# A mixture-of-experts feed-forward on one core: all eight experts for every row, or the two chosen ones on rows sorted by expert

## The chip, the core and the metric

The kernel runs on one core of a Trainium2 chip. The metric is the device time of one execution in microseconds (us). The kernel before has a median of 1144.69 us over three runs (1144.63 to 1145.36).

## What is computed

The input becomes 32 batches of 256 rows with 512 values (a token mix), then one layer of attention and one mixture of experts follow, each on a layer-normalised input and each added to its input.

```python
h = token_mix(...)                                   # (32, 256, 512)
# attention over the 512 positions of each batch, from n = layernorm(h)
scores = einsum('bci,bcj->bij', n, n); h = h + einsum('bij,bcj->bci', softmax(scores), n)
# experts: E = 8, FF = 128, top 2, from y = layernorm(h), row by row (8192 rows of 512)
top_scores, selected = top_k(y @ router_w.T, 2); weight = softmax(top_scores)
x1 = y_bf16 @ w1[e]; x3 = y_bf16 @ w3[e]             # 512 -> 128, for the two selected experts
h = h + sum over the two of weight * ((silu(x1) * x3) @ w2[e])   # 128 -> 512
```

## The kernel before

**Stages.** `build_tables` makes tables of powers on VectorE, ScalarE and GpSimd (TensorE idle). `mix_tokens` multiplies them with the input on TensorE and leaves all of h in SBUF. `tower` (L505) does attention and experts. One batch is 256 rows, two tiles c = 0, 1 of 128 partitions.

**The pipeline of the tower.** `run` (L571) calls `step(t, u, v, a)` on every engine: in one step batch t has its attention, u = t - 1 its router and the up half of its experts, v = t - 2 the rest of its experts and its output, and a = t + 1 is loaded, turned and normalised. 35 steps in all, the middle ones in a hardware loop. Within a step each engine's instructions stand in a fixed order written out by hand at the end of its block; semaphores hold them back where data is missing, and an engine never passes a waiting instruction.

**Attention.** TensorE makes four score tiles (`scores`, L670 to L672, three products of a high and a low half each), VectorE the row maximum (`row_max`, L946), ScalarE the exponential (`exp`, L840), VectorE the division, TensorE transposes it (`turn_probs`, helper at L64), ScalarE and VectorE split it into halves (`probs_hi` L850, `probs_lo` L959), and `context` (L704 to L706) multiplies with the normalised rows. `add_context` (L1012) adds to h, `moments` (L939, L942) take mean and variance, GpSimd makes scale and shift (`norm`, L625 to L630), ScalarE writes `whole` and the high half (`normalise`, L868). Two of the eight PSUM banks (A) serve all of it.

**Experts.** All eight are computed for all rows. The rows y are turned (`turn_y`), copied (`copy_yt`), and go as stationary operand through `router` (L742) and `up` (L758): 32 matmuls of 128x512 a batch, with the eight experts' w1 and w3 as moving operand, kept in SBUF as bf16 from the start. ScalarE takes Silu (L855), VectorE multiplies with x3 and with the gate of each expert (`hidden`, L999; the gate is 0 for six of eight). `turn_hidden` and `copy_hidden` (L1007) transpose the product, `down` (L779) is 16 matmuls of 128x512, which sum over the experts in PSUM, and `result` (L1016) adds the sum to h.

**Transfers.** SyncE issues those of the inputs (L114 to L120), of c (L72), one of h per step (L593) and two output stores (L598), each behind a wait on `result_ready`. GpSimd issues the weight loads once (L611, L642).

## Time and profile before

| | |
|---|---|
| Median of three runs | 1144.69 us |
| The profiled execution | 1145.49 us |
| Its span, first to last instruction | 1143.7 us |
| TensorE busy | 1000.6 us, 87% |
| VectorE busy | 933.1 us, 82% |
| ScalarE busy | 730.1 us, 64% |
| GpSimd busy | 422.5 us, 37% |
| Mean granted TensorE clock | 0.992 of full speed |
| DMA | 45.19 MB, mean 40 GB/s |

Durations are those of the profiled execution. Matmuls are pipelined, so the time from one start to the next is shorter than the duration that a row gives. Issuing a DMA, waiting and register work do not count as busy; SyncE does nothing else, so it has no share in the table.

### The profile page before, as it was taken

The numbers are of one execution on the slowest core, as the hardware profiler recorded it, in microseconds if no ns is written. First come the engines' busy times: TensorE is split into PE (matmuls) and PEld (weight loads), VectorE is DVE, ScalarE is ACT, GpSimd is POOL, SyncE is SP. The second block draws the span as 40 slices with busy tenths as digits, with TensorE's granted clock in tenths as the row PEclk, the third lists the DMA queues.
The fourth block names the chain that finished last, engine by engine and source line by source line (L and its number), as shares of the span: only waits on it lengthen the run. The fifth ranks groups of instructions, "written<-read, shape, count | busy, mean of one in ns | idle before, by whom it ended". The sixth has DMA issues, their size and how long they took to land.

```text
span 1143.7 us, 22893 instructions
## 1 busy us (share of the span) xinstructions
PE 1000.6 (87%) x6818; PEld 603.9 (53%) x6912; DVE 933.1 (82%) x2359; ACT 730.1 (64%) x1191; POOL 422.5 (37%) x618
## 2 busy tenths in 40 slices
PE   0006999948999999999999999999999999999997
PEld 0005899824555555555555555555555555555553
DVE  8998999845888887888888888888888888888875
ACT  5403666645666666767777767676677667666753
POOL 1675666563333333333333333333333333333321
PEclk9999999979999999999999999999999999999999
DMA  1001222191010001110000001100000000000001
GB/s 33 0 0 38 64 65 66 43 119 28 29 38 37 37 37 46 48 44 37 37 37 37 37 37 42 41 37 37 37 37 37 37 37 37 37 37 37 37 22 44
DMA packets 34417, 45.19 MB, mean 40 GB/s; under 512 B 12640, under 2 KB 22240, under 8 KB 34400
## 3 DMA queue, kind: packets, MB, share of 16 engines
q1 hardware_dynamic: 24912, 41.84, 10.1%
q0 software_dynamic: 9488, 3.15, 2.5%
q8 instruction: 8, 0.13, 0.1%
q14 instruction: 9, 0.07, 0.0%
HBM read 15.09 MB, written 16.78 MB: 28 GB/s over the span
## 4 chain that ended last, share of the span: by engine, by line
PE 54%; ACT 8%; issue 8%; DVE 6%; POOL 4%; POOLq 0%; ACTq 0%; DVEq 0%
PE bank L64 12%; PE bank L758 10%; PE bank L704 5%; PE bank L779 5%; PE bank L705 5%; PE bank L706 5%; PE bank L670 4%; PE bank L671 4%; PE bank L672 4%; ACT yt L845 3%; ACT x_hi L868 2%; DVE stats L939 2%; ACT p_hi L850 2%; POOL scale L627 2%; PE bank L742 1%
## 5 line engine op out<-in xcount | busy, mean ns | idle before, releaser
L758 PE MATMUL bank<-up,yt 128*128 128x512 bf16 x961 | 232.9, 379 | 3.4
L625 POOL TENSOR_SCALAR scale<-moments 128x1 f32<-128x1 f32 x128 | 28.5, 223 | 524.9 <-DVE moments L942 522.0
L492 PE MATMUL mix<-p,q 128*128 128x128 f32 x512 | 103.8, 285 | 102.6 <-DVE q L449 102.6
L758 PEld LDWEIGHTS bank<-up,yt 128*128 128x128 f16 x1024 | 98.8, 98 | 100.0 <-DVE hidden L999 0.6
L999 DVE SCALAR_TENSOR_TENSOR hidden<-bank,gates,silu 128x128 bf16<-128x128 f32 x512 | 140.7, 343 | 1.6 <-ACT silu L855 1.5
L492 PEld LDWEIGHTS mix<-p,q 128*128 128x128 f32 x512 | 79.2, 195 | 108.0 <-issue 107.9
L850 ACT ACTIVATE p_hi<-bank 128x512 f16<-128x512 f32 x128 | 76.1, 595 | 83.3 <-PE bank L64 79.3
L779 PE MATMUL bank<-down,hidden_t 128*128 128x512 bf16 x481 | 114.6, 379 | 3.4 <-DVE hidden_t L1007 1.7
L855 ACT ACTIVATE silu<-bank 128x512 f32<-128x512 f32 x128 | 76.4, 597 | 55.8 <-PE bank L758 55.5
L959 DVE TENSOR_TENSOR p_lo<-bank,p_hi 128x512 f16<-128x512 f32 x128 | 88.2, 689 | 18.2 <-ACT p_hi L850 17.1
L704 PE MATMUL bank<-p_hi,xt_hi 128*128 128x512 f16 x256 | 98.3, 384 | 2.8 <-ACT x_hi L868 0.5
L492 PE MATMUL mix<-p,q_part 128*128 128x128 f32 x512 | 100.6, 279 | 0.0
L670 PE MATMUL bank<-x_hi 128*128 128x512 f16 x256 | 97.9, 382 | 2.2 <-ACT probs L840 1.2
L840 ACT ACTIVATE probs<-bank,neg_max 128x512 f32<-128x512 f32 x128 | 86.8, 680 | 18.8 <-DVE neg_max L946 18.8
L705 PE MATMUL bank<-p_lo,xt_hi 128*128 128x512 f16 x256 | 98.0, 383 | 0.0
L706 PE MATMUL bank<-p_hi,xt_lo 128*128 128x512 f16 x256 | 98.0, 383 | 0.0
L671 PE MATMUL bank<-x_lo,x_hi 128*128 128x512 f16 x256 | 97.5, 381 | 0.0
L672 PE MATMUL bank<-x_hi,x_lo 128*128 128x512 f16 x256 | 97.3, 380 | 0.0
L946 DVE TENSOR_REDUCE neg_max<-bank 128x1 f32<-128x512 f32 x128 | 87.8, 686 | 10.8 <-PE bank L672 9.7
L415 ACT ACTIVATE h_t<-mix 128x512 f32 (+1 forms) x64 | 69.7, 1089 | 41.0 <-PE mix L492 41.0
L1012 DVE TENSOR_TENSOR h_t<-bank,h_t 128x512 f32 (+1 forms) x64 | 43.9, 686 | 59.9 <-PE bank L706 59.9
L868 ACT ACTIVATE whole<-h_t,shift,scale 128x512 f32 (+1 forms) x64 | 52.1, 815 | 59.2 <-POOL shift L630 58.0
(152 smaller groups left out, 2213.2 us busy)
## 6 DMA issues: line engine op xcount, KB each, us to landing
out<-h_t SPq DMA_DIRECT2D x64, 256.0 KB, 2.0
h<-h_t SPq DMA_DIRECT2D x31, 512.0 KB, 2.9
c<-in_c SPq DMA_DIRECT2D x128, 64.0 KB, 2.2
up<-in_w POOLq DMA_DIRECT2D x16, 128.0 KB, 4.4
down<-in_w POOLq DMA_DIRECT2D x1, 1024.0 KB, 10.3
h_t<-in_log_dt SPq DMA_DIRECT2D x1, 128.0 KB, 3.2
h_t<-in_w_imag SPq DMA_DIRECT2D x2, 64.0 KB, 2.7
h_t<-in_log_w_real SPq DMA_DIRECT2D x2, 64.0 KB, 2.5
```

The source lines that it names most:

```text
L64: return nc.tensor.matmul(out, in_, ident, is_transpose=True, start=start, stop=stop, skip_group_check=True)
L492: last = nc.tensor.matmul(PS[2 * p + s][:, h * P:(h + 1) * P], W[term][s][:, h, :, :].rearrange("p a1 a0 -> p (a1 a0)"), W["p"][p][:, :, s ...
L670: mm(bank, hi[:, rows], hi, start=(c == 0), stop=False)
L671: mm(bank, hi[:, rows], lo, start=False, stop=False)
L672: last = mm(bank, lo[:, rows], hi, start=False, stop=(c == HC - 1))
L704: mm(A[c][:], hi, W["p_hi"][:, j, :], start=(j == 0), stop=False)
L705: mm(A[c][:], hi, W["p_lo"][:, j, :], start=False, stop=False)
L706: last = mm(A[c][:], lo, W["p_hi"][:, j, :], start=False, stop=(j == LC - 1))
L758: last = mm(F[2 * half + w][:], W["yt"][:, c, 0, k, :], W["up"][:, k, half, w, :], start=(k == 0), stop=(k == LC - 1))
L779: last = mm(O_BANK[:], W["hidden_t"][:, c, e, :], W["down"][:, e, :], start=(e == 0), stop=(e == E - 1))
L850: S.activation(W["p_hi"][:, :, i * P:(i + 1) * P], A[i // 3][:].rearrange("j (k i) -> j k i", k=LC), ACT.Copy).then_inc(p_hi_ready, 1)
L999: last = V.scalar_tensor_tensor(out=W["hidden"][:, c, half * HALF + e, :], in0=F[2 * half + 1][:, e * P:(e + 1) * P], scalar=W["gates"][:, ...
```

## The change

Each row is sent through its two chosen experts alone. Four batches (`CHUNK`) form a chunk of 1024 rows with 2048 picks. `choose` and `rank` (a triangular matrix of ones on TensorE) give each pick its place behind the earlier picks of the same expert; `put` books it, and GpSimd scatters the row (`scatter`, four indirect transfers a batch) to that place in a DRAM table `sorted_y`, which has a region for every expert. After the chunk's last batch `make_table` derives, for 24 blocks of 128 rows, which expert a block belongs to and where it starts; some blocks lie past the rows in use. In the next chunk every step computes six blocks, in two parts of three: SyncE reads the block numbers into registers, loads the expert's w1, w3 and w2 (384 KB) and the block's rows, transposed by the DMA in four tiles of 128x128, and TensorE multiplies with the weights as stationary operand (48 passes of 128 columns), so that the hidden values come out turned. Tanh replaces Silu (x (tanh(x/2) + 1), the half being in the weights' norm). Each block's routed rows go from PSUM to a tile `routed` (two buffers) and by a store to `sorted_r` in DRAM. One chunk later GpSimd gathers the two picks of each row (`take`, four indirect transfers a batch) and VectorE adds them with their weights (`result`).

The pipeline is now chunk K by step i, with u = 4K + i: batch u + 2 is a, u + 1 is t, u is routed, chunk K - 1 has its experts, and batch u - 8 its result: 42 steps. At the start ScalarE's queue fills both DRAM tables with zeros, in 44 transfers of up to 1 MB. The experts' weights are put as bf16 in a DRAM table `experts` by 17 transfers from GpSimd's queue instead of in SBUF.

```diff
+CHUNK = 4
+FILL = 8
+PARTS = 2
+def fills(rows):
+    step = FILL * P
+    return [(first, min(step, rows - first) // P) for first in range(0, rows, step)]
 ...
         def _(act):
             S = nc.scalar
+            act.wait_ge(nothing_set, 1)
+            for table, nothing in (("sorted_y", T["nothing"][:]), ("sorted_r", T["nothing"][:].bitcast(BF16))):
+                rows, width = D[table].shape
+                for first, count in fills(rows):
+                    act.dma_start(D[table][first:first + count * P, :].rearrange("(p n) l -> p n l", p=P),
+                                  nothing.unsqueeze(1).to_broadcast([P, count, width])).then_inc(filled[table], DMA)
             act.wait_ge(inputs_here, 5 * DMA)
 ...
+def sorted_shape(B, HC, E):
+    tokens = CHUNK * HC * P
+    full = 2 * tokens // P + E - 1
+    per_step = -(-full // (CHUNK * PARTS)) * PARTS
+    blocks = CHUNK * per_step
+    return tokens, blocks, E * tokens + blocks * P
 ...
+        def at(K, i):
+            have = lambda b, end: b if not isinstance(b, int) or 0 <= b < end else None
+            u = K * CHUNK + i
+            step(i, have(u + 2, B), have(u + 1, B), have(u, B), have(K - 1, CHUNKS), have(u - 2 * CHUNK, B), K - 2)
 ...
         @block.sync
+            def step(i, a, t, u, kb, o, ko):
                 if a is not None and not (isinstance(a, int) and a == 0):
                     sp.wait_ge(x_turned, HC * a)
                     sp.dma_start(W["h"][:], T["h_t"][:, bass.ds(a, 1), :, :].rearrange("a o m h -> a (o m) h"))\
                         .then_inc(h_here, DMA)
+                if kb is not None:
+                    n = kb * CHUNK + i
+                    if i == 0:
+                        sp.wait_ge(table_ready, kb + 1)
+                        for p in range(2):
+                            sp.wait_ge(scattered[p], (kb + 1) * (CHUNK // 2 * PICKS * DMA))
+                    where = [sp.value_load(W["where"][0:1, i * STEP_BLOCKS + j:i * STEP_BLOCKS + j + 1],
+                                           min_val=0, max_val=2 * ROWS - P) for j in range(STEP_BLOCKS)]
+                    whose = [sp.value_load(W["whose"][0:1, i * STEP_BLOCKS + j:i * STEP_BLOCKS + j + 1],
+                                           min_val=0, max_val=E - 1) for j in range(STEP_BLOCKS)]
+                    for g in range(PARTS):
+                        wait(sp, down_ready, STEP_BLOCKS * n - STEP_BLOCKS + (g + 1) * THIRD)
+                        for j in range(THIRD):
+                            sp.dma_start(W["experts"][:, g, j, :],
+                                         D["experts"][bass.ds(whose[g * THIRD + j], 1), :, :].rearrange("o p n -> (o p) n"))\
+                                .then_inc(block_here[g], DMA)
+                            for k in range(LC):
+                                sp.dma_start_transpose(
+                                    W["block_yt"][:, g, j, k, :],
+                                    D["sorted_y"][bass.ds(where[g * THIRD + j], P), k * P:(k + 1) * P])\
+                                    .then_inc(block_here[g], DMA)
+                if o is not None:
+                    for c in range(HC):
+                        sp.wait_ge(result_ready, HC * o + c + 1)
+                        sp.dma_start(out[bass.ds(o, 1), c * P:(c + 1) * P, :].rearrange("o p l -> (o p) l"),
+                                     row(o, c)).then_inc(stored, DMA)
+                if kb is not None:
+                    for j in range(STEP_BLOCKS):
+                        sp.wait_ge(routed_ready, n * STEP_BLOCKS + j + 1)
+                        sp.dma_start(D["sorted_r"][bass.ds(where[j], P), :], W["routed"][:, j % 2, :])\
+                            .then_inc(routed_stored[j % 2], DMA)
 ...
         @block.gpsimd, in take() and in scatter(), each for c in range(HC), k in range(2):
+                            pool.indirect_dma_start(
+                                out=W["taken"][:, c, k, :], out_offset=None, in_=D["sorted_r"][:, :],
+                                in_offset=bass.IndirectOffsetOnAxis(ap=W["taken_from"][:, 2 * c + k:2 * c + k + 1], axis=0))\
+                                .then_inc(taken_here, DMA)
+                            pool.indirect_dma_start(
+                                out=D["sorted_y"][:, :], in_=W["y_hi"][:, i % 2, c, :], in_offset=None,
+                                out_offset=bass.IndirectOffsetOnAxis(
+                                    ap=W["put_at"][:, i % 2, 2 * c + k:2 * c + k + 1], axis=0))\
+                                .then_inc(scattered[i % 2], DMA)
 ...
         @block.tensor
+                def up(g):
+                    n = PARTS * (kb * CHUNK + i) + g
+                    pe.wait_ge(block_here[g], (kb * CHUNK + i + 1) * LOADS)
+                    wait(pe, hidden_ready, n)
+                    for j in range(THIRD):
+                        for w in range(2):
+                            for k in range(LC):
+                                last = mm(F[w][:, j * P:(j + 1) * P], expert(g * THIRD + j, (w * LC + k) * FF, FF),
+                                          W["block_yt"][:, g, j, k, :], start=(k == 0), stop=(k == LC - 1))
                     last.then_inc(up_ready, 1)
+                def down(j):
+                    n = kb * CHUNK + i
+                    pe.wait_ge(hidden_ready, PARTS * n + j // THIRD + 1)
+                    wait(pe, routed_ready, STEP_BLOCKS * n + j - 1)
+                    mm(O[j % 2][:], W["hidden"][:, j // THIRD, j % THIRD, :], expert(j, 2 * LC * FF, L),
+                       start=True, stop=True).then_inc(down_ready, 1)
+                # order: scores(0), scores(1), turn_y(0), turn_probs(0), router(0), turn_y(1), scores(2), turn_probs(1),
+                # router(1), scores(3), turn_probs(2), up(0), rank, turn_h(0), turn_probs(3), turn_h(1), up(1), down(0),
+                # down(1), context(0), down(2), down(3), context(1), down(4), turn_x hi, down(5), turn_x lo
 ...
         @block.scalar
+                def tanh(g):
+                    act.wait_ge(up_ready, n + 1)
+                    SC.activation(W["tanh"][:], F[0][:, 0:THIRD * P], ACT.Tanh, scale=0.5).then_inc(tanh_ready, 1)
+                def keep_routed(j):
+                    n = kb * CHUNK + i
+                    act.wait_ge(down_ready, STEP_BLOCKS * n + j + 1)
+                    wait(act, routed_stored[j % 2], (STEP_BLOCKS // 2 * n + j // 2) * DMA)
+                    SC.activation(W["routed"][:, j % 2, :], O[j % 2][:], ACT.Copy).then_inc(routed_ready, 1)
+                # order behind gap_exp: tanh(0), normalise x 0, probs_hi(3), keep_h(0), normalise x 1, keep_h(1), tanh(1),
+                # keep_routed(0) to (3), normalise_y(0), keep_routed(4), copy_xt_lo, keep_routed(5), normalise_y(1)
 ...
         @block.vector
+                def hidden(g):
+                    dve.wait_ge(tanh_ready, n + 1)
+                    V.scalar_tensor_tensor(out=W["tanh"][:], in0=W["tanh"][:], scalar=1.0, in1=F[0][:, 0:THIRD * P],
+                                           op0=ALU.add, op1=ALU.mult).then_inc(gate_ready, 1)
+                    dve.wait_ge(gate_ready, n + 1)
+                    wait(dve, down_ready, (n - PARTS + 1) * THIRD)
+                    V.tensor_tensor(W["hidden"][:, g, :, :].rearrange("p j n -> p (j n)"), F[1][:, 0:THIRD * P], W["tanh"][:],
+                                    ALU.mult).then_inc(hidden_ready, 1)
+                def result(k):
+                    for c in range(HC):
+                        if k == 0:
+                            dve.wait_ge(taken_here, (o + 1) * (PICKS * DMA))
+                        else:
+                            dve.wait_ge(first_added, HC * o + c + 1)
+                        V.scalar_tensor_tensor(out=row(o, c), in0=W["taken"][:, c, k, :],
+                                               scalar=W["taken_weight"][:, 2 * c + k:2 * c + k + 1], in1=row(o, c),
+                                               op0=ALU.mult, op1=ALU.add).then_inc((first_added, result_ready)[k], 1)
+                # order behind divide(3): hidden(0), moments x 0, probs_lo(3), moments x 1, put, hidden(1), result(0),
+                # add_context(0), moments y 0, result(1), add_context(1), moments y 1, copy_xt_hi, make_table (i = 3)
```

## Rows read from the trace of the kernel before

**Rows 1.** Page, table of engines: busy us, share of the span, instructions.
```profile
PE 1000.6 (87%) x6818; PEld 603.9 (53%) x6912; DVE 933.1 (82%) x2359; ACT 730.1 (64%) x1191; POOL 422.5 (37%) x618
```
**Rows 2.** Busy time by stretch: window, length, engines, then granted clock, DMA share, GB/s.
```profile
150.00:205.00 55.00, 52.17 (x437) 49.60 (x437) 50.13 (x69) 37.17 (x55) 35.89 (x28) 1.00 0.22 64
...
290.00:590.00 300.00, 295.76 (x1982) 164.91 (x2014) 247.11 (x709) 208.76 (x350) 94.46 (x175) 1.00 0.09 36
```
**Rows 3.** Chain of waits in order of time: start us, us, what.
```profile
485.12 1.73 PE bank L758 x8
...
512.61 1.73 PE bank L758 x8
```
**Rows 4.** Timeline of TensorE, first score matmul of the first and second attention step.
```profile
240.27 0.63 PE L670 MATMUL bank<-x_hi 128*128 128x512 f16 x1
...
268.18 0.39 PE L670 MATMUL bank<-x_hi 128*128 128x512 f16 x1 [1.05 <-DVE xt_hi L1020]
```
**Rows 5.** Busy time by stretch: the first attention step, and one full step.
```profile
240.27:268.18 27.91, 19.71 (x91) 9.04 (x89) 13.79 (x27) 13.21 (x23) 16.22 (x27) 0.84 0.98 123
480.85:508.33 27.48, 27.13 (x181) 15.10 (x184) 22.72 (x66) 19.14 (x33) 8.75 (x17) 1.00 0.10 38
```
**Rows 6.** Timeline of TensorE: eight transposes, and what starts behind them.
```profile
484.51 0.61 PE L64 MATMUL bank<-ident,x_hi 128*128 128x128 f16 x8
484.96 1.89 PE L758 MATMUL bank<-up,yt 128*128 128x512 bf16 x8
```
**Rows 7.** Costliest groups in ten steps (317.9 to 592.8): busy us, mean ns, idle before.
```profile
L999 DVE SCALAR_TENSOR_TENSOR hidden<-bank,gates,silu 128x128 bf16<-128x128 f32 x160 | 43.9, 343 | 0.0
...
L855 ACT ACTIVATE silu<-bank 128x512 f32<-128x512 f32 x40 | 23.9, 597 | 14.9 <-PE bank L758 14.7
L850 ACT ACTIVATE p_hi<-bank 128x512 f16<-128x512 f32 x40 | 23.8, 595 | 25.8 <-PE bank L64 24.4
...
L1016 DVE TENSOR_TENSOR h_t<-bank,h_t 128x512 f32 x20 | 13.8, 688 | 0.0
L1007 DVE COPY hidden_t<-bank 128x1024 bf16<-128x1024 bf16 x20 | 13.6, 680 | 0.0
...
L883 ACT ACT_TABLE_LOAD x10 | 12.8, 1283 | 0.2
L855 ACT ACT_TABLE_LOAD x10 | 12.8, 1283 | 0.2
```
**Rows 8.** Page, DMA queues, and DMA issues (KB each, median us to landing).
```profile
q0 software_dynamic: 9488, 3.15, 2.5%
...
out<-h_t SPq DMA_DIRECT2D x64, 256.0 KB, 2.0
...
c<-in_c SPq DMA_DIRECT2D x128, 64.0 KB, 2.2
up<-in_w POOLq DMA_DIRECT2D x16, 128.0 KB, 4.4
```
**Rows 9.** Instructions by tile: duration ns min/median/max of one DMA issue or register move.
```profile
L72 SPq DMA_DIRECT2D c<-in_c x128: 468/545/597, 4.4 to 216.1; - x128
L72 SPq MOVE c<-in_c x120: 29/29/38, 94.9 to 216.1; - x120
...
L593 SPq DMA_DIRECT2D h<-h_t x31: 486/497/542, 230.5 to 1061.4; - x31
...
L598 SPq DMA_DIRECT2D out<-h_t x64: 338/344/374, 300.9 to 1141.3; - x64
...
L118 SPq DMA_DIRECT2D h_t<-in_w_imag x2: 596/605/614, 1.2 to 2.5; - x2
...
L611 POOL DMA_DIRECT2D up<-in_w x16: 750/808/997, 231.6 to 249.0; - x16
```
**Rows 10.** Timelines of ScalarE and VectorE at the start: start us, us.
```profile
5.86 0.42 ACT L277 ACTIVATE h_t<-h_t 128x256 f32<-128x256 f32 x1 [3.85 <-DMA router_t<-in_router_t]
...
12.98 0.43 DVE L206 SCALAR_TENSOR_TENSOR h_t<-h_t 128x256 f32<-128x256 f32 x1
```
**Rows 11.** Timeline of SyncE at the start: eight c loads.
```profile
4.37 4.99 SPq L72 DMA_DIRECT2D c<-in_c  x8
```

More of the change, by code:

```diff
@@ L429, in _ @@
             store(GROUPS - 1, 1)
+            for table in ("sorted_y", "sorted_r"):
+                act.wait_ge(filled[table], len(fills(D[table].shape[0])) * DMA)
         @block.vector
@@ L512, in tower @@
     L = D["w1"].shape[1]
+    FF = D["w1"].shape[2]
     M = L // FINE
@@ L641, in step @@
                         load_ups(ups[FIRST_UPS:])
-                        pool.dma_start(W["down"][:], D["w2"].rearrange("e f d -> f e d")).then_inc(weights_here, DMA)
+                        pool.dma_start(D["experts"][:, :, 2 * LC * FF:], D["w2"]).then_inc(weights_here, DMA)
+                        route_constants()
+                if u is not None:
+                    scatter()
                 if t is not None:
@@ L1061, in step @@
                 if u is not None:
-                    hidden(u, 0, 0)
-                    hidden(u, 0, 1)
+                    put()
+                if kb is not None:
+                    hidden(1)
+                if o is not None:
+                    result(0)
                 if t is not None:
@@ L1073, in step @@
                     copy_xt_hi()
-                if u is not None:
-                    hidden(u, 1, 0)
-                    copy_hidden(u, 0)
-                if u is not None:
-                    assert gates.count == GATE_STEPS
+                if u is not None and i == CHUNK - 1:
+                    make_table(kb + 1 if kb is not None else 0)
             run(dve, step)
```

515 lines of the change are left out of this document (309 added, 206 removed).

## The prediction

> **What bounds the kernel now.** I read the engine table of the page first: TensorE is busy 87% of the span, VectorE 82%, SyncE not at all since it only issues transfers [rows 1]. The average hides three stages, so the table of busy time by stretch comes next. Up to about 229 us the tables and the token mix run, which the change touches only at their start. From then on one batch passes per step, and in the 300 us from 290 TensorE is busy 295.8 us at full clock, VectorE 247.1, ScalarE 208.8, GpSimd 94.5, and the DMA engines 9% [rows 2]. The chain of waits shows the same group of eight up matmuls at 485.12 and at 512.61: a step is 27.49 us [rows 3]. So TensorE sets the step now and nearly nothing waits in it.
>
> How long would a step be if TensorE had less to do? The first attention step has no expert work at all, and from its first score matmul to that of the next it takes 27.9 us [rows 4]. The clock was lower there (matmuls at 0.63 instead of 0.38 us, mean clock 0.84), and TensorE was busy 19.7 us [rows 4, 5]; at full clock at most some 4.5 us of that go. The chain scores, maximum, exponential, division, transposes, context, normalisation is thus some 24 us long by itself. An estimate, but it says that the step cannot fall far below 24 us however light the experts become.
>
> **What the change takes off.** An up matmul of 512 columns passes in 0.216 us (eight in 1.73) [rows 3]; a 128-column pass with its own weight load in 0.056 (eight transposes in 0.45) [rows 6]. Per step TensorE loses 32 up and 16 down matmuls at 0.216 and 16 transposes at 0.056, 11.3 us; it gets 48 up passes at 0.056, 6 down at 0.216 and 5 rank matmuls, 4.3 us. So 7.0 us go, from 27.1 to 20 of work. VectorE loses 16 gate products (4.4 us), two copies, two results and the gate sums, about 8.5, and gets four products of 384 columns, four weighted additions of 512 at up to 0.69 and some fifteen small operations, about 7.5: it stays near 22. ScalarE loses four Silu and two table loads of 1.28 and gets two Tanh and six copies at 0.60: near 19 [rows 7]. GpSimd gets eight indirect transfers; the trace has none, and by its own plain ones at 0.81 us that is 6.5 us on 8.7 [rows 5, 9]. None of these engines is the new bound.
>
> **What the change adds: a ring through SyncE's queue.** SyncE now issues per step 1 load of h, 12 register loads, 6 weight loads, 24 transposing loads, 2 output stores and 6 stores of routed blocks, in this order and one behind another. The issue itself takes SyncE 0.344 us for an output store, 0.497 for h, 0.545 for a c load, 0.59 to 0.61 for the first loads, and 0.029 for a register move beside each [rows 9]. Weight loads and routed stores are nearest to the output store: 0.373 with the move. A transposing load has no row: below 0.373, above 0.634 (the longest issue and a move); I take the middle, 0.50, since it is dynamic like the first and reads short runs like the c loads. A register load from SBUF has no row either: below the 0.029 of a move, above the longest issue, 0.6; I take 0.3.
>
> The order makes a ring of it. The weight and transposing loads of step n+1 stand behind the routed stores of step n, and those stand behind the output stores, which wait for result(1) on VectorE, which is queued behind add_context(0), so behind context(0) on TensorE, which stands behind up(1), which waits for the last transposing load of step n. Nothing of step n+1 can be fetched ahead. Once round:
>
> - last routed store and h: 0.87. Register loads 12 x 0.3 = 3.6. Weight loads 6 x 0.373 = 2.2. Transposes 24 x 0.50 = 12.0. Landing of the last: 2.2 for c loads alone, 4.4 for the small up loads [rows 8]; 3.0.
> - Then up(1) 1.35, two downs 0.43, context(0) 2.6; add_context(0) 0.7, moments 1.0, result(1) 1.4 on VectorE; two output stores 0.74 and the first routed store 0.37. keep_routed(2) waits until that store has landed (2.0 by the output stores [rows 8]), takes 0.6; its store 0.37, landing 2.0 again before keep_routed(4), 0.6; copy_xt_lo 1.0; keep_routed(5) 0.6. Together 16.
>
> Behind the waiting instructions stand others: rank, turn_h and turn_probs(3) behind up(0) on TensorE, normalise_y and copy_xt_lo behind keep_routed(2) on ScalarE, so the attention of the step is dragged along and cannot catch up. Two additions I count at nothing: the scatter, which has the ring's length until its rows are read, and make_table, some fourteen small VectorE operations once in four steps beside ScalarE's last copies; without that cover it is 3 us eight times, 24.
>
> The sum is 37.7 us a step against 27.49. Lower ends (0.029 a register load, 0.373 a transpose, landing 2.0, tail 14.5): 28.9. Upper ends (0.6, 0.634, 4.8, 17): 47.3. Even the lower end is longer than the step of before, and TensorE's 7 us are no longer on the path. The four first expert steps have no results to store (tail 10, 31.7 us), the last four no attention (32).
>
> Of SyncE's register load only the Trainium skill has a price. Its page "DMA: Bandwidth & Descriptors", section "Latency and other measured facts", gives a floor of about 600 ns for a load of a tensor into registers. By that the twelve would be 7.2 us and the time some 115 us above my sum; no run here shows it.
>
> **The ends of the pipeline.** ScalarE must issue 44 fills of 1 MB before its first exponential. At 0.50 each (0.344 to 0.605) that is 22 us from 0.9. VectorE wants that exponential's result at 13.0, where it has it now since ScalarE starts it at 5.86 [rows 10]: the tables come 10.3 us later (3.5 to 15), and everything up to the tower with them. Before, 32 steps followed the first; now there are four attention steps without experts (25 us: the chain of 24 and some routing), 4 at 31.7, 24 at 37.7, 4 at 32, and four that only gather and add: four indirect issues 3.2, landing about 3.5, four additions 2.8, serial because the buffer is single: 9.5 each.
>
> Sum against the profiled execution, 1145.49 us (1.8 outside the span of 1143.7, and 0.8 above the median of 1144.69): 268.2 to the second score step [rows 4] + 10.3 + 100 + 126.8 + 904.8 + 128 + 38 + 2.7 for the last store + 1.8 = **1581 us**; I say 1580. With the lower ends (attention 24, both short kinds 24) 1290, with the upper ones 1900.
>
> **Rivals.**
>
> 1. *Faster: the attention chain is the bound.* If SyncE's issues were nearly free, the step would be the 24 us of the chain and the end steps 14: 268 + 3.5 + 96 + 24 x 24 + 96 + 56 + 40 + 2 = 1138. For it: TensorE does lose 7 us. Against it: with everything else at its lower end a transposing load would have to issue in under 0.17 us, half the shortest issue in the trace. The Trainium skill speaks for it: the same page, "Issuing engines are not separate DMA queues", calls the time a sequencer needs to start a DMA usually small relative to the DMA. Here an output store costs 0.344 us of issue beside 2.0 to land [rows 8, 9], so the trace agrees for one transfer and not for 42 in a row. 0.10, of which 0.02 within the bound of no change.
> 2. *The fills block ScalarE.* They are 46 MB. The c loads, runs of 1 KB too, moved 64 GB/s at a DMA share of 0.22 [rows 2], 291 at full share: 158 us. If ScalarE's queue takes only a few such transfers before it stalls, its first exponential comes near 150 instead of 23, and the time is some 1710. Eight small loads in a row at an even 0.62 each show no stall, but they are 64 KB each [rows 11]. 0.20.
> 3. *The transposed data is slow, not its issue.* A packet of GpSimd's queue took 48 ns of one engine (9488 in 2.5% of 16 engines' span) [rows 8]. At 128 packets a tile, 24 tiles are 9.3 us, hidden under 12 us of issue. At four packets a row they are 37, each half of the loads takes 18.5, the step some 61: 2300. Nothing in the trace shows a transposing transfer. 0.10.
>
> **Chances.** The ring 0.60, rivals 0.10, 0.20, 0.10. Some 0.2% tell a change from none here. Slower 0.90, same 0.02, faster 0.08. Range 1290 to 1850: rival 1 lies below it, rival 3 and the ring's highest ends above, rival 2 in it.
>
> **What would show it.** In the trace after: SyncE issuing back to back for some 18 us a step and then waiting for result_ready and routed_ready; TensorE idle before up(0) and up(1) with a transposing load or a weight load as releaser; TensorE's busy share near 20 in 38; a step length near 38 that is the same in steps with little else. Steps of 24 with SyncE idle most of the time would prove the ring wrong; the first ScalarE activation far past 25 us would show rival 2; DMA engines busy all step rival 3.

## The result and the profile after

The changed kernel takes 2517.24 us (median of 4 runs, 2512.64 to 2518.83) against 1145.03 us: 2.1975 times as long, 95% interval 2.1937 to 2.2013. The direction was forecast, the size was not: 1580 was said, and 2517 lies far outside 1290 to 1850.

The page after, table of engines, against [rows 1]; then two lines of its chain of waits (shares of the span):

```profile
PE 990.1 (39%) x6752; PEld 661.4 (26%) x6752; DVE 912.6 (36%) x2144; ACT 693.1 (28%) x1224; POOL 706.6 (28%) x946
...
SPq 48%; PE 10%; issue 10%; DMA 7%; DVE 6%; ACT 3%; POOL 2%; ACTq 0%; DVEq 0%; POOLq 0%
SPq L685 35%; SPq L671 4%; SPq L681 4%; DMA sorted_r<-routed 4%; PE bank L920 3%; SPq L673 3%; DMA block_yt<-sorted_y 3%; DVE h_t L1233 2%; ACT routed L1012 2%; PE bank L851 1%; PE bank L852 1%; PE bank L853 1%; PE bank L928 1%; DVE stats L1104 1%; PE bank L67 1%
```

No engine is busy 40% of the time, and 48% of the chain is SPq: SyncE issuing transfers and reading registers, which no busy share counts. L685 alone, the transposing loads, is 35%.

Busy time by stretch after (columns as in [rows 2, 5]): the start, 500 us of the tower, and one full step:

```profile
0.00:100.00 100.00, 0.00 (x0) 0.00 (x0) 8.52 (x25) 0.00 (x0) 2.94 (x16) 1.00 1.01 340
...
500.00:1000.00 500.00, 219.56 (x1497) 140.87 (x1494) 176.89 (x489) 149.33 (x276) 132.21 (x201) 0.72 0.29 89
1183.80:1245.28 61.48, 25.71 (x180) 16.49 (x179) 21.21 (x56) 17.79 (x33) 17.97 (x27) 0.72 0.31 98
```

Two things make it long. For its first 100 us the kernel does hardly anything but move data, at 340 GB/s; and a full step is 61.48 us, of which TensorE works 25.7, at a granted clock of 0.72 where it had 1.00.

The timeline of SyncE through that step shows where it goes (start us, us; register instructions are not listed):

```profile
1183.80 1.01 SPq L692 DMA_DIRECT2D out<-h_t  x2
1185.00 6.70 SPq L697 DMA_DIRECT2D sorted_r<-routed  x6
1191.93 0.55 SPq L661 DMA_DIRECT2D h<-h_t  x1
1199.91 0.37 SPq L681 DMA_DIRECT2D experts<-experts_b  x1
1200.41 4.95 SPq L685 DMA_TRANSPOSE block_yt<-sorted_y  x4
...
1228.90 0.44 SPq L681 DMA_DIRECT2D experts<-experts_b  x1
1229.47 4.92 SPq L685 DMA_TRANSPOSE block_yt<-sorted_y  x4
1245.28 1.01 SPq L692 DMA_DIRECT2D out<-h_t  x2
```

From the load of h at 1191.93 to the first weight load at 1199.91 stand the twelve register loads. Then six blocks of loads run back to back until 1234.39, and from there SyncE waits for result(0) until 1245.28. The lines by tile give the price of each instruction (ns min/median/max), against [rows 9]:

```profile
L671 SPq TENSOR_LOAD <-where x192: 260/268/849, 527.0 to 2412.5; - x192
L671 SPq FUSED_REGOPS  x192: 147/147/178, 527.5 to 2412.8; - x192
...
L681 SPq DMA_DIRECT2D experts<-experts_b x192: 341/440/453, 534.5 to 2444.8; - x192
...
L685 SPq DMA_TRANSPOSE block_yt<-sorted_y x768: 1094/1149/1982, 535.0 to 2449.2; - x192
...
L697 SPq DMA_DIRECT2D sorted_r<-routed x192: 332/332/421, 574.3 to 2464.7; - x192
```

TensorE's side of the same step, from its timeline: both up groups wait for the transposing loads.

```profile
1218.49 2.74 PE L920 MATMUL bank<-block_yt,experts 128*128 128x128 f16 x24 [17.40 <-DMA block_yt<-sorted_y]
...
1235.67 2.74 PE L920 MATMUL bank<-block_yt,experts 128*128 128x128 f16 x24 [6.16 <-DMA block_yt<-sorted_y]
```

ScalarE's timeline at the start answers to [rows 10]: its first exponential, at 5.86 before, starts at 131.92, behind 44 fills.

```profile
1.23 62.03 ACTq L290 DMA_DIRECT2D sorted_y<-nothing  x22
63.29 67.30 ACTq L290 DMA_DIRECT2D sorted_r<-nothing  x22
130.63 1.28 ACT L293 ACT_TABLE_LOAD   x1 [130.63 <-issue]
131.92 0.42 ACT L293 ACTIVATE h_t<-h_t 128x256 f32<-128x256 f32 x1
```

The last view of this kernel is its page's list of DMA issues (KB each, us to landing), against [rows 8]:

```profile
experts<-experts_b SPq DMA_DIRECT2D x192, 384.0 KB, 3.2
sorted_r<-routed SPq DMA_DIRECT2D x192, 128.0 KB, 1.7
...
block_yt<-sorted_y SPq DMA_TRANSPOSE x768, 2.3
```

### The profile page after: what moved, and what is told of

The parts are those of the page before. It is cut to its first block, busy times and chain, and to the rows that moved or that the text cites. A ratio compares the mean times of both kernels' runs of the same rounds, so it can differ in the third digit from the quotient of the medians.

```text
span 2511.0 us, 26598 instructions
## 1 busy us (share of the span) xinstructions
PE 990.1 (39%) x6752; PEld 661.4 (26%) x6752; DVE 912.6 (36%) x2144; ACT 693.1 (28%) x1224; POOL 706.6 (28%) x946
## 4 chain that ended last, share of the span: by engine, by line
SPq 48%; PE 10%; issue 10%; DMA 7%; DVE 6%; ACT 3%; POOL 2%; ACTq 0%; DVEq 0%; POOLq 0%
SPq L685 35%; SPq L671 4%; SPq L681 4%; DMA sorted_r<-routed 4%; PE bank L920 3%; SPq L673 3%; DMA block_yt<-sorted_y 3%; DVE h_t L1233 2%; ACT routed L1012 2%; PE bank L851 1%; PE bank L852 1%; PE bank L853 1%; PE bank L928 1%; DVE stats L1104 1%; PE bank L67 1%
## 5 line engine op out<-in xcount | busy, mean ns | idle before, releaser
L920 PE MATMUL bank<-block_yt,experts 128*128 128x128 f16 x1536 | 175.3, 313 | 812.1 <-DMA block_yt<-sorted_y 812.1
L920 PEld LDWEIGHTS bank<-block_yt,experts 128*128 128x128 bf16 x1536 | 158.5, 147 | 832.3 <-issue 455.1
L1216 DVE SCALAR_TENSOR_TENSOR tanh<-tanh,bank 128x384 f32<-128x384 f32 x64 | 35.5, 554 | 894.0 <-ACT tanh L1006 894.0
L1006 ACT ACTIVATE tanh<-bank 128x384 f32<-128x384 f32 x64 | 31.4, 491 | 814.7 <-PE bank L920 814.7
L1012 ACT ACTIVATE routed<-bank 128x512 bf16<-128x512 f32 x192 | 107.1, 595 | 243.2 <-DMA sorted_r<-routed 234.2
L767 POOL DMA_INDIRECT sorted_y<-y_hi,put_at x128 | 127.7, 997 | 78.8 <-DVE put_at L1183 44.5
L757 POOL DMA_INDIRECT taken<-sorted_r,taken_from x128 | 126.8, 991 | 60.0 <-issue 32.5
L67 PE MATMUL bank<-ident,h 128*128 128x128 f32 x248 | 66.2, 420 | 166.6 <-DVE p_lo L1124 166.6
L928 PE MATMUL bank<-experts,hidden 128*128 128x512 bf16 x192 | 81.8, 485 | 116.3 <-ACT routed L1012 115.7
L67 PE MATMUL bank<-ident,probs 128*128 128x128 f32 x512 | 93.8, 314 | 81.7 <-DVE probs L1118 67.5
L1026 ACT ACTIVATE whole<-bank,shift,scale 128x512 f32<-128x512 f32 x64 | 49.8, 778 | 254.7 <-POOL shift L742 254.7
```

The source lines that it names most:

```text
L67: return nc.tensor.matmul(out, in_, ident, is_transpose=True, start=start, stop=stop, skip_group_check=True)
L757: pool.indirect_dma_start(out=W["taken"][:, c, k, :], out_offset=None, in_=D["sorted_r"][:, :], in_offset=bass.IndirectOffsetOnAxis(ap=W[" ...
L767: pool.indirect_dma_start(out=D["sorted_y"][:, :], in_=W["y_hi"][:, i % 2, c, :], in_offset=None, out_offset=bass.IndirectOffsetOnAxis(ap= ...
L920: last = mm(F[w][:, j * P:(j + 1) * P], expert(g * THIRD + j, (w * LC + k) * FF, FF), W["block_yt"][:, g, j, k, :], start=(k == 0), stop=( ...
L928: mm(O[j % 2][:], W["hidden"][:, j // THIRD, j % THIRD, :], expert(j, 2 * LC * FF, L), start=True, stop=True).then_inc(down_ready, 1)
L1012: SC.activation(W["routed"][:, j % 2, :], O[j % 2][:], ACT.Copy).then_inc(routed_ready, 1)
```

## The experiments

The runs form two ladders. One starts at the changed kernel and makes its expert part lighter, the other takes the expert part out and looks at what routing alone has done to the attention. A step is the mean over eight steps of the loop, from one load of h to the eighth behind it; for e13, e15 and e16 over four; which steps are taken moves it by up to 0.5 us. Ratios are to the kernel before, with their 95% intervals.

| run | edit | us | ratio | step |
|---|---|---|---|---|
| after | | 2517.2 | 2.1975 (2.1937 to 2.2013) | 62.1 |
| e1 | plain loads in place of transposing ones | 2062.3 | 1.8021 (1.7985 to 1.8058) | 49.1 |
| e2 | one plain load per block | 1973.1 | 1.7241 (1.7207 to 1.7276) | 46.8 |
| e5 | one load per part | 1846.4 | 1.6134 (1.6102 to 1.6166) | 42.4 |
| e6 | after, six routed buffers | 2424.6 | 2.1184 (2.1149 to 2.1220) | 59.3 |
| e10 | after, fills moved | 2402.7 | 2.0999 (2.0899 to 2.1098) | 62.5 |
| e17 | after, six register loads fewer | 2406.9 | 2.1016 (2.0981 to 2.1051) | 59.1 |
| e8 | e2, six buffers, output stores later | 1910.8 | 1.6700 (1.6651 to 1.6748) | 45.5 |
| e9 | e8, expert work behind the context | 1830.5 | 1.5998 (1.5933 to 1.6063) | 41.8 |
| e12 | e9, two orders restored | 1702.3 | 1.4884 (1.4859 to 1.4909) | 37.5 |
| e14 | all repairs, transposing loads kept | 2243.7 | 1.9607 (1.9575 to 1.9640) | 57.9 |
| e13 | after without the expert part | 1589.5 | 1.3895 (1.3867 to 1.3923) | 35.8 |
| e15 | e13, two orders restored | 1469.2 | 1.2844 (1.2803 to 1.2884) | 33.3 |
| e16 | e15 with filler matmuls | 1438.6 | 1.2563 (1.2538 to 1.2588) | 31.4 |
| e7 | before with fewer expert matmuls | 1134.1 | 0.9911 (0.9883 to 0.9940) | |

**The transposing loads, e1.** Each becomes a plain load of the same tile, so the transposition is left out.

```diff
-                                sp.dma_start_transpose(
+                                sp.dma_start(
                                     W["block_yt"][:, g, j, k, :],
                                     D["sorted_y"][bass.ds(where[g * THIRD + j], P), k * P:(k + 1) * P])\
```

> Each of the 24 transposing loads of a step becomes a plain load of the same 128x128 tile (same bytes, same short rows, same number, same order); the transposition is left out. Theory A, the ring through SyncE is long because a transposing load occupies SyncE for 1.24 us from start to start: a plain load with a register address should occupy it some 0.5 us, the step falls from 61.5 us by 24 x 0.74 = 18, and over 32 steps the time falls by some 570 us, to 1950 (1850 to 2050). Rival B, the data of the short rows is what is slow and the issue only shows it: no change, 2517 within 60. Rival C, most of the time sits in TensorE's lower clock: no change either, and the step stays near 61.

Measured 2062 us, 12 above the expected range: 455 less, or 14.2 us for each of 32 expert steps. The same line by tile, and the page's DMA issue:

```profile
L685 SPq DMA_DIRECT2D block_yt<-sorted_y x768: 328/333/1627, 533.0 to 1995.7; - x192
```

```profile
block_yt<-sorted_y SPq DMA_DIRECT2D x768, 32.0 KB, 2.4
```

The issue falls from 1149 to 333 ns (from 1.27 to 0.51 us from start to start), the landing stays (2.3 and 2.4 us). So the cost of a transposing load lies in its issue, not in its data. SyncE's loads of a step now take 15.7 us (1004.79 to 1020.45) instead of 34.5, 18.8 less, but the step is only 13.0 shorter; where the rest went e2 shows. The Trainium skill says of transposing DMAs on trn2 that they are as fast as regular ones ("Advanced Engine Details and Errata", section "X-Bar Transpose (TRN2)"): the landing of e1 agrees, the issue of 1.149 beside 0.333 us does not.

**Fewer loads still, e2 and e5.** e2 reads a whole block by one load (again without the transposition); e5 issues one weight load per part and nothing else after the first expert step, so it computes on stale blocks.

```diff
-                            for k in range(LC):
-                                sp.dma_start_transpose(W["block_yt"][:, g, j, k, :], ...)
+                            sp.dma_start(W["block_yt"][:, g, j, :, :].rearrange("p k n -> p (k n)"),
+                                         D["sorted_y"][bass.ds(where[g * THIRD + j], P), :])
```

> Each block's rows come by one plain load of 128 rows of 1 KB in place of four transposing loads (same bytes); the transposition is left out. Theory A: SyncE is relieved of 24 x 1.24 us and gets 6 x 0.5, the step falls by 26.8 us to some 35, the time by some 860 us, to 1660 (1560 to 1760). Rival B (bytes): no change where bytes bind; where short rows bind, as much as here but then the plain tiles of the other run must have stayed slow. Rival C: over 2300.

> The loads of a step are left out but for one weight load per part (the first expert step still loads all), so that the experts work on stale rows; register loads, routed stores, gathers and all compute stay. Theory A: what is left of the ring is 7.4 us of register loads, the landing of two loads and the tail of 16 to 18 us, a step of 28 to 31 us, time 1450 to 1560 (the stalled start of 120 us is in it). Rival C (clock or another engine holds the step): over 1700. If the chain of attention alone were the bound, 24 us a step: 1320.

Both came out far above what was expected: 1973 and 1846. Twelve loads now take 6.5 us instead of 34.5, but the step is 46.8, not the 35 expected. SyncE's timeline in e2 shows the new place of the wait:

```profile
1028.99 0.36 SPq L681 DMA_DIRECT2D experts<-experts_b  x1
...
1031.83 0.33 SPq L684 DMA_DIRECT2D block_yt<-sorted_y  x1
...
1035.15 0.33 SPq L684 DMA_DIRECT2D block_yt<-sorted_y  x1
1057.84 1.02 SPq L690 DMA_DIRECT2D out<-h_t  x2
1059.05 7.72 SPq L695 DMA_DIRECT2D sorted_r<-routed  x6
1069.83 0.53 SPq L661 DMA_DIRECT2D h<-h_t  x1
1078.18 0.37 SPq L681 DMA_DIRECT2D experts<-experts_b  x1
```

From the last load at 1035.5 SyncE waits 22 us for the results, where it waited 10.9 in the step above. TensorE's timeline has up(0) between the two:

```profile
1036.55 2.74 PE L918 MATMUL bank<-block_yt,experts 128*128 128x128 f16 x24 [6.30 <-DMA block_yt<-sorted_y]
```

The ring is the same, and its other half, the attention that stands between up(0) and result(0), had run in part beside the long issue: it is now in the open, 21 us from 1036.55 to 1057.84. The landing is in the open too. The last load of the first part is issued at 1031.83, and up(0) starts 4.7 us later; the median landing of a block's rows is 4.8 us in e2, where it was 2.3. So loads that follow each other this fast land later, which the expectation of e2 did not have.

**Single terms of the ring, e6 and e17.** Six routed buffers in place of two, so that no copy waits for a store of its own step; and constants for the six loads that say whose weights a block takes.

```diff
-                        ... D["sorted_r"][bass.ds(where[j], P), :], W["routed"][:, j % 2, :])
+                        ... D["sorted_r"][bass.ds(where[j], P), :], W["routed"][:, j, :])
-                    wait(act, routed_stored[j % 2], (STEP_BLOCKS // 2 * n + j // 2) * DMA)
+                    wait(act, routed_stored[j % 2], STEP_BLOCKS // 2 * n * DMA)
```

> The routed rows of a step go to six buffers in place of two, so that ScalarE no longer waits for a store to land within a step. Theory A, with the landing of stores as a part of the ring: keep_routed(2) to (5) no longer wait for 8 us on ScalarE, the last routed store comes some 2.8 us earlier, 28 to 32 steps of it are 80 to 90 us: 2400 to 2470. If the landing is no part of the ring, no change: 2517 within 10.

```diff
-                    whose = [sp.value_load(W["whose"][0:1, ...], min_val=0, max_val=E - 1) for j in range(STEP_BLOCKS)]
+                    whose = list(range(STEP_BLOCKS))
```

> The changed kernel with the six register loads of the blocks' experts replaced by constants (block j of a step reads the weights of expert j: which expert computes a block is changed by that); the six loads of the blocks' rows stay. The prediction took 12 register loads at 3.6 us a step. By the trace after, 12 take 7.4 us on SyncE, on the ring of stores, register loads and transposing loads: six fewer take 3.7 us from each of 32 steps, 118 us, 2400 us in all (2380 to 2420). If the register loads were beside the ring (rival), within 20 us of 2517; at the predicted price, 2460.

Both as expected, 2425 and 2407: over 32 steps 2.9 us a step for the landing of stores, 3.4 for six register loads, so 6.9 for twelve. Both stand on the ring, nearly one for one (2.8 and 3.7 were expected).

**The fills, e10.** SyncE issues the fills of sorted_y behind the first c loads, and those of sorted_r in the four steps before the first expert step.

```diff
             S = nc.scalar
-            act.wait_ge(nothing_set, 1)
-            for table, nothing in (("sorted_y", T["nothing"][:]), ("sorted_r", T["nothing"][:].bitcast(BF16))):
-                ...
```

> The 22 fills of sorted_y go to SyncE's queue while it is idle in the table stage, the 22 of sorted_r into the four attention steps without experts; nothing else changes. Theory: ScalarE's first exponential waited 117 to 120 us for the fills, and all of it comes back: 2395 to 2405. Rival: the fills only move, and the token mix or the first steps lose what the tables win: 2450 to 2520.

2402.7, 115 less, as expected. SyncE's timeline shows the same 61 us for 22 fills, now beside the tables; the first load of h is at 229.8 again, where [rows 9] have it at 230.5:

```profile
9.49 60.98 SPq L135 DMA_DIRECT2D sorted_y<-nothing  x22
94.72 121.28 SPq L81 DMA_DIRECT2D c<-in_c  x120
229.83 0.55 SPq L660 DMA_DIRECT2D h<-h_t  x1
```

**The attention chain before, e7.** The kernel before with a quarter of its up matmuls and half of its down matmuls: the rest of the experts' sums is left out.

```diff
-                        for k in range(LC):
+                        for k in range(1):
...
-                    for e in range(E):
+                    for e in range(HALF):
```

> The kernel before with a quarter of its up matmuls and half of its down matmuls left out: TensorE loses 24 x 0.216 + 8 x 0.216 = 6.9 us a step, what the change takes off it (7.0), and nothing else changes. Theory: the chain of attention is some 24 us long by itself, so the step falls from 27.5 only to 24 to 25: 1030 to 1080. Rival: TensorE stays the bound, the step falls to 20.6: some 925.

1134 us, 10 less, where 1030 to 1080 was expected. TensorE's window answers to the second of [rows 2]:

```profile
290.00:590.00 300.00, 238.55 (x1648) 129.88 (x1668) 248.73 (x715) 207.36 (x352) 96.00 (x176) 0.98 0.09 36
```

It lost 57 us of work in 300, 5.2 a step, and the step hardly moved: behind TensorE's work stands another chain of 27 us. It holds the attention, but also what e7 leaves of the experts on the other engines (VectorE is still busy 249 us of the 300), so e7 does not give the length of attention alone. Experts lighter on TensorE alone were worth 1% here.

**Taking the waits apart, e8, e9, e12.** On e2 (so without the transposition), one edit after another: six buffers, and output stores behind the routed stores on SyncE (e8); up, tanh, hidden and down placed behind the context on all three engines (e9); the scatters behind norm(t, 1) and y_lo on GpSimd, and probs_hi(3) ahead of normalise x0 on ScalarE, where it stood before the change (e12).

SyncE in e8, with the six routed stores moved ahead of the output stores:

```diff
+                if kb is not None:
+                    for j in range(STEP_BLOCKS):
+                        sp.wait_ge(routed_ready, n * STEP_BLOCKS + j + 1)
...
                 if o is not None:
                     for c in range(HC):
```

TensorE in e9 (ScalarE and VectorE likewise, and down behind turn_x):

```diff
-                if kb is not None:
-                    up(0)
                 if u is not None:
                     rank()
...
                 if t is not None:
                     context(0)
+                if kb is not None:
+                    up(0)
```

GpSimd in e12:

```diff
-                if u is not None:
-                    scatter()
                 if t is not None:
                     for c in range(HC):
                         norm(t, 1, c)
...
+                if u is not None:
+                    scatter()
```

> Whole-block loads (transposition left out), six routed buffers, and SyncE's output stores behind the routed stores. Theory A2: with the loads cheap, the step is a chain that runs from up(0) through the second half of attention, result and two landings of routed stores to the last store, then register loads, loads, up(0) again; the landings (7 to 8 us a step of ScalarE's waiting) stand on it, since normalise_y and copy_xt_lo wait behind them. Step 46 goes to 38: 1973 falls to 1690 to 1790. If the landings do not stand on it: 1920 to 1975.

> As the run with whole blocks, six buffers and late output stores, and besides up(0), up(1) and what follows them stand behind context(0) and context(1) on TensorE, ScalarE and VectorE, so that attention never waits for a load. Theory A2, the in-line place of up(0) is what joins the loads' time to attention's: the two run side by side, step 31 to 35, time 1540 to 1680. Rival D, the ring through SyncE (register loads 7.4, loads 6.5, landing, compute, stores) is as long as before without attention in it: no better than the run without the move, within 40 us.

> e9 with two places in the order of the attention's instructions changed: GpSimd issues its four scatters behind norm(t, 1) and y_lo instead of ahead of them, and ScalarE runs probs_hi(3) ahead of normalise x0 as it did before the change. Transposition is left out as in e2. Theory A3 (what is left of the step in e9, some 40.5 us, is the attention chain itself, made longer by routing instructions that stand ahead of it on GpSimd and ScalarE): the waits for POOL shift (5.8 us by normalise_y, 4.0 us by normalise x0) and for DVE p_lo (4.6 us) shrink, 5 to 8 us less in each of some 34 steps, 1560 to 1660 us in all. Rival R (SyncE's own work of a step sets it: stores 3.4, out stores 1, h, register loads 7.5, loads 6.5 with their landing): no more than 30 us less than e9's 1830.

e8 and e9 missed by 120 and 150 us; e12 by 42. In e2 ScalarE waited 8.2 us a step for routed stores to land (73.5 us, 9 times, in the 400 us from 900); in e8 that wait is gone, and the step is only 1.3 us shorter. So the wait was as long as thought, but another chain of nearly the same length stood behind it. What is long in e9 the waits of 400 us say (waited for: us in total, times, longest):

```profile
ACT whole L1021 <- POOL shift L740: 144.3, 29, 7.5
...
PE bank L67 <- DVE p_lo L1114: 62.9, 30, 4.6
```

and in e12:

```profile
ACT whole L1021 <- POOL shift L740: 63.1, 43, 2.4
...
PE bank L67 <- DVE p_lo L1113: 32.0, 30, 1.4
```

Both waits halve, though 400 us now hold 10.7 steps instead of 9.6, and 128 us go. Five instructions in the wrong place on two lightly used engines cost twice what the buffers and the late output stores of e8 gave (62). The two orders were not run apart.

**Routing without experts, e13, e15, e16.** The whole expert part is left out, then the two orders of e12 are restored, then 36 matmuls on constants are added in TensorE's waits.

On every engine in e13, with EXPERTS = False (the waits of the gathers for routed stores and of the table for register loads go with it):

```diff
-                if kb is not None:
+                if kb is not None and EXPERTS:
```

TensorE in e16, idle(16) behind turn_y(0) and idle(4) in five later places:

```diff
+                def idle(n):
+                    for _ in range(n):
+                        mm(F[0][:], ident16, T["nothing"][:], start=True, stop=True)
```

> The changed kernel with the whole expert part left out (no register loads, no block loads, no up, tanh, hidden, down, no stores of routed rows; the rows gathered are the zeros of the fills). What stays is attention, router, ranks, scatters, gathers, the tables and the fills. The prediction took an attention-only step at 25 us: tables and fills end at 349 us in the trace, 30 further steps at 25 us and 110 us for what lies behind the last h load give some 1210 us. Theory A3 (attention with routing is itself 33 us a step, as the six h loads ahead of the first expert step are 165 us apart, and longer once the gathers stand at the head of GpSimd's step): 33 to 40 us a step, 1450 to 1620 us.

> e13 with the two order changes of e12 (scatters behind norm(t, 1) and y_lo on GpSimd, probs_hi(3) ahead of normalise x0 on ScalarE), the expert part left out as there. Theory A3: the order of these instructions is most of the difference between a routed attention step and the 27 us of the kernel before, so 27 to 31 us a step, 1290 to 1400 us. Rival: the routing work itself (more instructions on VectorE, GpSimd's indirect DMAs of some 1.25 us each), wherever it stands: within 40 us of e13.

> e15 (no expert part, changed order) with 36 matmuls of 128 x 512 on constants added to each attention step, written to a bank that nothing reads and placed where TensorE waited: 16 behind turn_y(0), four each at five later places. In e15 TensorE's granted clock is 0.79 in a stretch of the steps against 1.00 before the change, and a step is 33 us against 27. Theory C (the lower clock, which came with the expert matmuls' going, lengthens the attention's own matmuls, which stand on its chain): the clock rises to 0.95 or more, and the chain's matmuls, some 22 us a step at 0.79, lose 3 to 4 us a step, 1340 to 1400 us in all. Rival (the step's length is set by VectorE and GpSimd, the clock is a result of the waiting): the fillers add to the step or hide in the waits, 1450 to 1600 us.

e13 is as the theory had it, 1589.5: with no experts at all the changed kernel is 39% slower than the one before that computes all of them; 115 of the 445 us are the fills (e10). In e13 the longest wait of 400 us was

```profile
ACT whole L1024 <- POOL shift L743: 183.6, 34, 8.2
```

which is the scatter ahead of norm(t, 1): four indirect issues, 1.05 us each in these 400 us, stand on GpSimd before the short operations that the chain needs. The order takes 120 us of it back (e15), but not the 190 to 300 that were expected: without gathers a step is 29.1 us (ten loads of h from 348.97 span 262.16), with them 33.3. The windows of e15 and e16 show the clock's part, e15 first; in the window from 400 no step gathers, in the one from 800 every step does:

```profile
400.00:600.00 200.00, 136.28 (x852) 73.33 (x850) 113.83 (x327) 97.03 (x172) 87.42 (x139) 0.85 0.09 36
800.00:1200.00 400.00, 267.54 (x1508) 138.94 (x1507) 246.72 (x660) 170.84 (x304) 225.92 (x316) 0.79 0.18 63
```

```profile
400.00:600.00 200.00, 171.02 (x1088) 90.50 (x1087) 114.41 (x329) 95.83 (x170) 87.28 (x139) 0.97 0.09 36
800.00:1200.00 400.00, 329.93 (x2082) 172.46 (x2080) 258.47 (x694) 180.78 (x322) 239.89 (x333) 0.96 0.19 68
```

The fillers raise the granted clock from 0.79 to 0.96 and take 1.9 us from the step with gathers; a step without gathers stays (29.1 and 29.3), at 0.85 and 0.97. So neither side of that bet won: 1438.6 lies between the two ranges. The fillers gave back 31 us in all, less than half of what the theory asked for. That is a net figure, since they take time on TensorE themselves; what else makes the steps of 29 and 31 us longer than 27.5 was not taken apart.

**All repairs with the real loads, e14.** The orders of e9 and e12, six buffers, late output stores and moved fills, on the changed kernel with its transposing loads.

> All repairs that leave the function of the changed kernel as it is, with its transposing loads kept: six routed buffers, output stores behind the routed stores, expert work placed behind the attention on TensorE, ScalarE and VectorE, the two order changes of e12, and the fills moved out of ScalarE's queue as in e10. What remains by the theory is SyncE's issuing: 24 transposing loads at 1.24 us and 6 weight loads at some 0.5 us, 12 register loads in 7.4 us, 8 stores in 4.4 us, some 45 to 50 us a step if nothing else is on the ring: 1950 to 2120 us. If the order of the work were the larger cause (rival), the step would come near 36 us and the time near 1650; if landing data and not issuing were, it would stay above 2250.

2243.7: above the expected 1950 to 2120, and so near the rival's 2250 (landing data) that the time alone does not decide. SyncE's timeline does:

```profile
1092.36 0.35 SPq L689 DMA_DIRECT2D experts<-experts_b  x1
...
1121.23 4.92 SPq L693 DMA_TRANSPOSE block_yt<-sorted_y  x4
1134.83 3.42 SPq L700 DMA_DIRECT2D sorted_r<-routed  x6
1138.59 0.97 SPq L705 DMA_DIRECT2D out<-h_t  x2
1139.81 0.55 SPq L660 DMA_DIRECT2D h<-h_t  x1
1148.92 0.35 SPq L689 DMA_DIRECT2D experts<-experts_b  x1
1149.40 1.16 SPq L693 DMA_TRANSPOSE block_yt<-sorted_y  x1
```

The expectation added up SyncE's work (33.8 of loads, 4.7 of stores, 0.8 for h, 8.6 of register loads: 47.9) and forgot the 8.7 us from the last load to the first routed store, in which up(1), tanh, hidden, down and the copy pass: 56.6. The loads of the next step stand behind those stores and cannot use that time. And the first transposing load after a pause of over 20 us in such loads takes 1.16 us like all others, so it is not a full queue that makes it long. The distance from e14's step to e12's, 20.4 us, is what 24 transposing loads cost over six plain ones of whole blocks once the rest is repaired. The stores were not put on another queue and the loads were not moved ahead of them, so how far this version goes stays open. No version of the changed kernel here comes near the one before.

## Why the prediction was wrong

What bounds the kernel before: right in part. "TensorE sets the step" holds for its busy share, but e7 shows another chain of 27 us right behind it. The 24 us of attention were read too low. They come from the first attention step, 27.9 us, less "at most some 4.5 us" for its lower clock, and that does not come back: the steps of e16 without gathers take 29.3 us at a granted clock of 0.97, those of e15 29.1 at 0.85. Both hold some routing besides.

The ring through SyncE's queue: right as a mechanism, each link of it. By the timeline of the step above and in the prediction's order, predicted and measured:

| term | predicted | measured | from the timelines |
|---|---|---|---|
| h (predicted with the last routed store) | 0.87 | 0.8 | 1191.70 to 1192.48 |
| register loads | 3.6 | 7.4 | 1192.48 to 1199.91 |
| weight and transposing loads | 14.2 | 34.5 | 1199.91 to 1234.39 |
| landing of the last | 3.0 | 1.3 | to up(1) at 1235.67 |
| up(1) to the last routed store | 16 | 17.5 | to 1253.16, the end of six stores from 1246.47 |
| sum | 37.7 | 61.5 | |

The step that failed is "Transposes 24 x 0.50 = 12.0": a load is 1.149 us busy and 1.27 from start to start, outside the bounds of 0.373 to 0.634. That makes 30.5 us for 24 loads, 18.5 more than predicted, of the 23.8 by which the whole step is longer. The bounds were the nearest rows, but of another operation: an upper end taken from plain loads says nothing of a transposing one, and the range should have been opened for it. The landing and the tail were within 2 us. The register load, 0.3 within bounds up to 0.6, is 0.62 on average (7.4 by 12; most take 0.55: 0.268 of load, 0.147 and 0.018 of address work, and gaps). The Trainium skill gives about 600 ns as the floor of a tensor load ("DMA: Bandwidth & Descriptors", "Latency and other measured facts"): this case agrees for the load with its address work, and e17 with 3.4 us for six, but the load instruction alone stays under it with 0.268. The "42 in a row" of rival 1 are 39 transfers by the prediction's own list.

Rival 2, the fills, was true as well, and not in the ring's place: 44 issues stall ScalarE to 130.6 us, one every 2.94, where 0.50 was counted. Its estimate of 158 us from the c loads' rate was near; the transfers ran at 340 GB/s. Giving it a chance as an alternative to the ring was the error of form: both hold at once, and their costs add. Rival 3 (transposed data is slow) gave the right step length, 61, by luck, for a wrong reason: the landing is 2.3 us and the DMA engines are at 0.31. Rival 1 (1138 us if the ring were nearly free) is refuted by e13: without any ring the kernel stays at 1589, of which the fills are 115.

"Two additions I count at nothing: the scatter ..." failed: its cover was right, that nobody waits long for its data, but it also stands ahead of norm(t, 1) on GpSimd. An attention step with routing, before any gather, is 33 us (six loads of h from 348.96 span 165.36) instead of 25. With the two orders restored the same five steps of e15 are 28.5, so the order is 4.5 us of the 8, and the rest is the chain that was read too low, and the routing's own work. The other addition, make_table, stays covered: where the hardware loop has ended, the step that holds it is no longer than its neighbours (61.4 us to the routed stores at 2055.45). Inside the loop the step at the end of each pass is 3.5 us longer (64.9, one in four), which no term had.

The sum of misses, from the distances of the first routed stores of the steps and of the loads of h:

| part | predicted | measured | difference |
|---|---|---|---|
| tables and fills (first load of h, 230.47 and 348.96) | 10.3 | 118.5 | 108 |
| 4 attention steps | 25 | 33.0 | 32 |
| 4 first expert steps | 31.7 | 57.6 | 104 |
| 24 full steps (747.02 to 2231.88) | 37.7 | 61.9 | 580 |
| 4 last expert steps (to 2459.10) | 32 | 56.8 | 99 |
| 4 gathering steps | 9.5 | 10.5 | 4 |

Together 927 of the 936 us.

## What to carry to other kernels

When a change turns computing into addressing, add up the issuing queue first, instruction by instruction, since no busy share shows it; and for an operation with no row of its own take no upper bound from a neighbour that does less. A chance given to mechanisms that can hold together must let their costs add. And a wait that is taken away is worth only the distance to the next chain: with the transposition left out, the step of this kernel went from 62 to 42 us over four such removals, each worth less than the wait that it took away, and a good part of the rest hung on the order of five instructions on engines that were 28% busy.

## What the runs showed of the hardware

- A transposing load of a 128 x 128 tile of two-byte elements holds SyncE 1.149 us (1.27 from start to start), a plain one of the same tile 0.333 (0.51), at the same landing (2.3 and 2.4 us).
- Loads of 384 and 128 KB in turn, one issued every 0.52 us, land later: 4.8 us in the median for the 128 KB ones of e2.
- A queue of 1 MB transfers stalls the engine that issues it at the pace of the data: one issue per 2.94 us on ScalarE, 46 MB at 340 GB/s with a DMA share of 1.01. On SyncE 22 of them took 61 us.
- A register load with its bounds takes 0.62 us from start to start on average (0.55 for most), where a move takes 0.029 [rows 9].
- An indirect transfer of 128 rows holds GpSimd 1.0 us (998 and 1004 ns in the steps after), where a plain one took 0.808 [rows 9]; four in a row start 1.27 us apart.
- The mean granted clock was 0.79 over 400 us of e15 (TensorE busy 268), 0.96 over the same window of e16 (330) and 0.98 over 300 us of e7 (239). With the fillers, e16 was 31 us shorter than the 1469 of e15.
